# Third feed-forward as products of rounded parts, and the order of small products in two attentions

## The edit

In the third feed-forward every fp32 operand is split into a high part, rounded to `F32R`, and the rest, rounded as well. Each product becomes three: high by high, high by the low of the one, low of the other by high. The low parts of weights, inputs and hidden values lie in place of the fp32 values (`rounded` makes a second name for the same memory). ScalarE rounds the weights and the hidden values, GpSimd subtracts for the low weights, VectorE for the low inputs and hidden values. The jobs go through the first half of the rows, then the second; the down products follow each job one behind and sum up in four banks, and the normalisation of the first half runs inside the second. The last three jobs' down products are ordered by row tile.

In the small attention without rotary positions 36 pieces instead of 24 precede the first maxima, the other 60 are spread evenly over the 24 pairs, and the third group of heads is loaded after all stores. In both, idle products are added: in pairs 19 to 23 of the attention with rotary positions, and in both in the loop's first four and last sixteen steps.

```diff
+    def rounded(self, of, name, shape):
+        return self.nc.alloc_sbuf_tensor_at(name, shape, F32R, offset=self.starts[of])
...
+        if by_halves:
+            self.steps = [step for p in (0, 2) for step in ([(0, p)], [(0, p + 1), (1, p)], [(1, p + 1)])]
...
         for p in range(NT // 2):
-            self.scale(act, 0 if self.last else 1, p)
+            if p >= scaled:
+                self.scale(act, 0 if self.last else 1, p)
...
+    SLOTS_H = 4
+    LATE = NM - SLOTS_H
...
-        hT, silu = sb("hT", [P, NM, T]), sb("silu", [P, 2, 512])
+            return chip.placed(mem, "l2f_" + n, shape, dt, w.side)
+        g_high, u_high, dn_high = (sb(n, shape, F32R) for n, shape in
+                                   (("g_high", [P, KC, INTER]), ("u_high", [P, KC, INTER]), ("dn_high", [P, NM, D])))
+        g_low, u_low, dn_low = (chip.rounded("l2f_" + n, f"l2f_{n}_low", shape) for n, shape in
+                                (("g", [P, KC, INTER]), ("u", [P, KC, INTER]), ("dn", [P, NM, D])))
+        hid, hid_high = sb("hid", [P, SLOTS_H, 512]), sb("hid_high", [P, SLOTS_H, 512], F32R)
+        hid_low = chip.rounded("l2f_hid", "l2f_hid_low", [P, SLOTS_H, 512])
+        y_low = chip.rounded("yT", "l2f_y_low", [P, KC, T])
+        f_r = chip.rounded("f", "l2f_y_high", [P, NT, D])
...
+        norms = stage_norms(chip, (s_f, b_f), lambda t: chip.f[:, t, :], lambda t: t, by_halves=True)
+        jobs = [(h, m) for h in range(2) for m in range(NM)]
...
+        def y_high(h, c):
+            return f_r[:, 4 * h:4 * h + 4, c * P:(c + 1) * P]
...
+        def read_downs(n):
+            return n + 1 if n < NM - 1 else n
...
+                def gate_up(n):
+                    h, m = jobs[n]
+                    M = rows_of(m)
+                    if n >= 2:
+                        pe.wait_ge(s_h, n - 1)
+                    for k, (w_high, w_low) in enumerate(((g_high, g_low), (u_high, u_low))):
+                        for part in range(3):
+                            for c in range(KC):
+                                if part == 0:
+                                    if c == 0 and h == 0:
+                                        wait_w_high(pe, m, k)
+                                    if m == 0 and k == 0:
+                                        wait_y_high(pe, h, c)
+                                elif part == 1 and m == 0 and k == 0:
+                                    pe.wait_ge(s_yl, 4 * h + c + 1)
+                                elif part == 2 and c == 0 and h == 0:
+                                    pe.wait_ge(s_wl, 3 * m + k + 1)
+                                mm = nc.tensor.matmul(ps[0:M, 2 * (n % 2) + k, :],
+                                                      (w_low if part == 2 else w_high)[:, c, cols_of(m)],
+                                                      y_part(y_low, h, c) if part == 1 else y_high(h, c),
+                                                      start=part == 0 and c == 0, stop=part == 2 and c == KC - 1)
                     mm.then_inc(s_g, 1)
-                pe.wait_ge(s_d, 32)
-                pe.wait_ge(s_h, len(jobs))
-                for t in range(NT):
-                    if t >= 2:
-                        pe.wait_ge(s_f, b_f + t - 1)
-                    for m in range(NM):
-                        M = P if m < FULL else REST
-                        mm = nc.tensor.matmul(ps[:, 6 + t % 2, :], hT[0:M, m, t * P:(t + 1) * P], dn[0:M, m, :],
-                                              start=m == 0, stop=m == NM - 1)
+                def down(n, t):
+                    h, m = jobs[n]
+                    M = rows_of(m)
+                    q = slice(t * P, (t + 1) * P)
+                    for part, (a, b) in enumerate(((hid_high, dn_high), (hid_high, dn_low), (hid_low, dn_high))):
+                        mm = nc.tensor.matmul(ps[:, 4 + t, :], a[0:M, n % SLOTS_H, q], b[0:M, m, :],
+                                              start=m == 0 and part == 0, stop=m == NM - 1 and part == 2)
+                    return mm
+                def all_down(n):
+                    h, m = jobs[n]
+                    pe.wait_ge(s_hl, n + 1)
+                    if h == 0:
+                        pe.wait_ge(s_wl, 3 * m + 3)
+                    for t in range(4):
+                        if h == 1 and m == 0:
+                            pe.wait_ge(s_f, b_f + t + 1)
+                        mm = down(n, t)
+                        if m == NM - 1:
+                            mm.then_inc(s_row, 1)
+                    if m < NM - 1:
+                        mm.then_inc(s_dn, 1)
+                for n in range(2 * NM):
+                    gate_up(n)
+                    if 0 < n <= NM + LATE:
+                        all_down(n - 1)
+                all_down(NM + LATE)
+                for t in range(4):
+                    for n in range(NM + LATE + 1, 2 * NM):
+                        pe.wait_ge(s_hl, n + 1)
+                        mm = down(n, t)
                     mm.then_inc(s_row, 1)
                 norms.tensor(pe)
...
+                def cast_y(h, c):
+                    nc.scalar.copy(y_high(h, c), y_part(yT, h, c).rearrange("p (t q) -> p t q", q=P)).then_inc(s_ya, 1)
+                def cast_w(m):
+                    for k in range(3):
+                        if m or k:
+                            wait_loaded(act, m, k)
+                            nc.scalar.copy(weight(m, k, 1), weight(m, k, 0)).then_inc(s_wh, 1)
+                for c in (0, 2, 3):
+                    cast_y(0, c)
+                cast_w(0)
+                cast_w(1)
                 act.wait_ge(s_s, 48)
-                for n, (m, h) in enumerate(jobs):
-                    M = P if m < FULL else REST
+                for n, (h, m) in enumerate(jobs):
+                    M = rows_of(m)
                     act.wait_ge(s_g, n + 1)
-                    if n >= 2:
-                        act.wait_ge(s_h, n - 1)
-                    nc.scalar.activation(silu[0:M, n % 2, :], ps[0:M, 2 * (n % 3), :], ACT.Silu,
+                    if n >= SLOTS_H:
+                        if n - SLOTS_H == NM - 1:
+                            act.wait_ge(s_row, b_row + 4)
+                        else:
+                            act.wait_ge(s_dn, read_downs(n - SLOTS_H))
+                    nc.scalar.activation(hid[0:M, n % SLOTS_H, :], ps[0:M, 2 * (n % 2), :], ACT.Silu,
                                          scale=sc[0:M, 0:1]).then_inc(s_silu, 1)
-                norms.scalar(act)
+                    if n + 2 < NM:
+                        cast_w(n + 2)
+                    if NM - 5 <= n < NM - 1:
+                        cast_y(1, n - NM + 5)
+                    act.wait_ge(s_h, n + 1)
+                    nc.scalar.copy(hid_high[0:M, n % SLOTS_H, :], hid[0:M, n % SLOTS_H, :]).then_inc(s_hh, 1)
+                    if n in (NM + 5, NM + 6):
+                        norms.scale(act, 1, n - NM - 5)
+                norms.scalar(act, scaled=2)
...
+                def low_y(h, c):
+                    wait_y_high(dve, h, c)
+                    nc.vector.tensor_tensor(y_part(y_low, h, c).rearrange("p (t q) -> p t q", q=P),
+                                            y_part(yT, h, c).rearrange("p (t q) -> p t q", q=P),
+                                            y_high(h, c), ALU.subtract).then_inc(s_yl, 1)
+                def row_out(t):
+                    dve.wait_ge(s_row, b_row + t + 1)
+                    nc.vector.tensor_scalar(chip.f[:, t, :], ps[:, 4 + t % 4, :], sc[:, 2:3], None,
+                                            ALU.mult).then_inc(s_f, 1)
+                wait_loaded(dve, 0, 0)
+                nc.vector.tensor_copy(weight(0, 0, 1), weight(0, 0, 0)).then_inc(s_yd, 1)
+                nc.vector.tensor_copy(y_high(0, 1), y_part(yT, 0, 1).rearrange("p (t q) -> p t q", q=P)).then_inc(s_yd, 1)
+                for c in range(KC):
+                    low_y(0, c)
                 dve.wait_ge(s_s, 48)
-                for n, (m, h) in enumerate(jobs):
-                    M = P if m < FULL else REST
+                for n, (h, m) in enumerate(jobs):
+                    M = rows_of(m)
+                    slot = hid[0:M, n % SLOTS_H, :]
                     dve.wait_ge(s_silu, n + 1)
-                    nc.vector.scalar_tensor_tensor(out=hT[0:M, m, 512 * h:512 * h + 512],
-                                                   in0=ps[0:M, 2 * (n % 3) + 1, :], scalar=sc[0:M, 1:2],
-                                                   in1=silu[0:M, n % 2, :], op0=ALU.mult,
-                                                   op1=ALU.mult).then_inc(s_h, 1)
-                for t in range(NT):
-                    dve.wait_ge(s_row, b_row + t + 1)
-                    nc.vector.tensor_scalar(chip.f[:, t, :], ps[:, 6 + t % 2, :], sc[:, 2:3], None,
-                                            ALU.mult).then_inc(s_f, 1)
```

(144 more changed lines are left out.)

## What the kernel has to compute

```python
def _silu(x):
    return jax.nn.silu(x)

# third feed-forward, as the kernel computes it: y is [1024, 512], INTER = 1376
hidden = _silu(gate_scale * (y @ gate_w.T)) * (up_scale * (y @ up_w.T))
out = down_scale * (hidden @ down_w.T)

# attention of layers 1 and 2, for each head
probs = jax.nn.softmax(scores / sqrt(16), axis=-1)
out = probs @ v

# behind each of them
x = x + _layernorm(out)
y = _layernorm(x)
```

## Baseline

| | |
|---|---|
| median of three runs | 2464.71 us |
| profiled execution, its own time | 2451.58 us |
| its span | 2449.8 us |
| TensorE busy | 2207.0 us (90%) |
| VectorE busy | 1495.8 us (61%) |
| ScalarE busy | 1276.5 us (52%) |
| GpSimd busy | 596.0 us (24%) |

### Profiler output for the unedited kernel

The page is one execution under the profiler, slowest core; times in us unless marked ns, Lnnn a source line. Parts: engine busy times, 40 slices in busy tenths (PEclk is TensorE's granted clock), DMA queues, the critical chain, the costliest instruction groups (busy, mean ns, idle before and its releaser), DMA issues. The chain is left out here.

```text
span 2449.8 us, 34913 instructions
## 1 busy us (share of the span) xinstructions
PE 2207.0 (90%) x12768; PEld 1290.9 (53%) x12768; DVE 1495.8 (61%) x2176; ACT 1276.5 (52%) x2133; POOL 596.0 (24%) x496
## 2 busy tenths in 40 slices
PE   5797999999999799999999959799999999999877
PEld 4565777777777575444444334234444444444443
DVE  2575777777777434579999754359999821113253
ACT  4464667776777421248888842038888842100321
POOL 1464666666666301130000013000000000001210
PEclk9898999999999899989999979899999999999888
DMA  2782111111111321140010010601121030000010
GB/s 77 235 251 65 53 57 55 56 56 52 59 53 48 111 78 45 55 107 21 21 40 21 2 69 22 167 26 27 27 45 36 2 139 20 0 0 0 0 31 35
DMA packets 82920, 138.72 MB, mean 57 GB/s; under 512 B 31201, under 2 KB 41185, under 8 KB 82802
## 3 DMA queue, kind: packets, MB, share of 16 engines
q1 hardware_dynamic: 82802, 137.11, 19.1%
HBM read 95.65 MB, written 41.03 MB: 56 GB/s over the span
## 5 line engine op out<-in xcount | busy, mean ns | idle before, releaser
L2379 POOL TENSOR_TENSOR l0a_p_low<-yT,l0a_p_high 128x1024 fp32r<-128x1024 f32 (+7 forms) x256 | 389.1, 1538 | 237.7 <-ACT l0a_p_high L2403 236.0
L198 POOL TENSOR_TENSOR applied<-prepared,neghalf 128x2 f32<-128x2 f32 x64 | 50.6, 791 | 1384.3 <-DVE prepared L160 1384.3
L1656 DVE TENSOR_REDUCE l2a_mx<-ps 128x2 f32<-128x1024 f32 x256 | 310.4, 1224 | 56.2 <-PE ps L1470 55.5
L1656 DVE TENSOR_REDUCE l1a_mx<-ps 128x2 f32<-128x1024 f32 x256 | 310.0, 1224 | 38.4 <-PE ps L1470 37.6
L1611 ACT ACTIVATE l1a_prob<-ps 128x512 f32<-128x512 f32 x512 | 278.3, 596 | 66.5 <-PE ps L1489 47.8
L1611 ACT ACTIVATE l2a_prob<-ps 128x512 f32<-128x512 f32 x512 | 278.3, 596 | 62.9 <-PE ps L1489 43.0
L2441 DVE TENSOR_REDUCE l0a_mx<-ps 128x1 f32<-128x512 f32 (+3 forms) x384 | 206.3, 551 | 76.2 <-PE ps L2284 55.2
L2456 DVE TENSOR_TENSOR yT<-ps,l0a_mrows 128x1024 f32<-128x1024 f32 (+7 forms) x256 | 192.9, 754 | 88.5 <-PE ps L2308 80.8
L2397 ACT ACTIVATE yT<-yT 128x1024 f32<-128x1024 f32 (+7 forms) x256 | 175.1, 684 | 116.9 <-DVE yT L2456 116.9
L2403 ACT CAST l0a_p_high<-yT 128x1024 fp32r<-128x1024 f32 (+7 forms) x256 | 172.5, 674 | 14.3
L2284 PE MATMUL ps<-l0a_k_high,l0a_q_high 128*128 128x512 f32 (+3 forms) x384 | 143.0, 387 | 35.3 <-DVE l0a_mx L2441 23.7
(11 more groups left out here) (306 smaller groups left out, 3929.7 us busy)
## 6 DMA issues: line engine op xcount, KB each, us to landing
l0a_q<-l0a_q SPq DMA_DIRECT2D x32, 512.0 KB, 3.3
l0q_woh<-in_l0a_wo SPq DMA_DIRECT2D x16, 512.0 KB, 4.9
l0a_q<-f SPq DMA_DIRECT2D x32, 256.0 KB, 4.7
l0a_q<-l0q_q_pe SPq DMA_DIRECT2D x32, 256.0 KB, 3.7
l0a_recip_rows<-l0a_recip_row SPq DMA_DIRECT2D x32, 256.0 KB, 3.4
l0a_o<-l0a_o_pair SPq DMA_DIRECT2D x16, 512.0 KB, 2.8
yT<-l0a_o SPq DMA_DIRECT2D x16, 512.0 KB, 3.3
l2a_k<-l2a_k_parts SPq DMA_DIRECT2D x16, 256.0 KB, 4.4
```

Source lines behind the costliest of these rows:

```text
L1656: nc.vector.tensor_reduce(mx[:, u % 2, :, p, t, c], banks(("pair", m)), AX.X, ALU.max).then_inc(s_red, 1)
L2379: nc.gpsimd.tensor_tensor(p_low[:, j % 4, P * j:T], prob[:, j % 4, P * j:T], p_high[:, j % 4, P * j:T], ALU.subtract).then_inc(s_pl, 1)
```

## Forecast, written ahead of the run

TensorE was taken to set the pace in the third feed-forward; 43 us there, 6 from the second attention's order and 8 from the clock, less 2 for idle products, made 55 us, so 2411 us, range 2399 to 2430.

## Measured

Faster: a run takes 2.3% less time than it did.

The changed kernel took 2408.73 us, median of four runs (2406.83 to 2411.77), against 2464.74 us for the kernel before (four runs, 2463.24 to 2470.21). The ratio is 0.977 with a 95% interval of 0.9741 to 0.9799: faster by about 56 us. The profiled execution took 2407.87 us, its span 2406.1 us.

The account below looks back on a forecast made before the run.

Parts of the forecast that it names:

- the 43 forecast: Third feed-forward: net about 43 us less, from 47 us on the products, two things given back and a gap gone.
- 8 less 2: Idle products in both small attentions: about 4 us won in each in the first steps, 2 us lost in the last.
- The products: Third feed-forward: 264 fp32 products become three each, three in 0.68 us; 180 us in place of 227, 47 us less.
- the other engines would hide the rounding: Third feed-forward: rounding on ScalarE, VectorE and GpSimd, under 5 us of work for any in a job of about 8 us.
- the way to a slower kernel that the forecast named: Feed-forward chain not hidden, 22 jobs with 3 us bare each, nothing won in attentions: about 2485 us; chance of slower 0.03.
- The start of the feed-forward: Third feed-forward: the first products wait for rounded inputs, 2 to 3 us given back.
- The end of the feed-forward: Third feed-forward: last four row tiles end about 2 us apart, more normalisation lies bare, about 3 us given back.
- The gap of 1.65 us ahead of the down products: Third feed-forward: the 1.65 us gap ahead of the down products goes.
- The order in the second attention: Second small attention: twelve pieces earlier and a later load fill part of waits of 9.3 and 6.1 us; 6 us less.
- The clock: First steps of both small attentions: eight products take 0.64 instead of 1.08 us if idle products hold the clock; 4 us each.
- The tails: Last steps of the attentions: the idle products may cost 2 us in all.

## Afterwards

### Why the prediction was right

The forecast was 2411 us (2399 to 2430); measured were 2408.7 us, against 2464.7 before. The main cause is the one that was named: in the third feed-forward TensorE sets the pace, and 264 fp32 products of 0.86 us became 792 products of rounded parts at 0.232 us. In the traces the stage went from 244.3 to 207.6 us, 36.8 us less; with the feed-forward changed alone the kernel took 2435.6 us, 30 us less than the kernel before timed beside it. Most of the rest is the clock in the two attentions: with their new order as well, but without the idle products (products that compute nothing and only keep TensorE busy), the kernel took 2431.4 us, and with them 2408.7.

That the sum came within 3 us is in part luck. The feed-forward gave 6 us less than the 43 forecast by the traces, and 13 less by the timed medians; the new order gave less than its 6; the idle products gave 22.6 us net where 8 less 2 were forecast.

- The products. Three in 0.68 us were forecast, 47 us less in all. The pace was right to 2.5%: behind the start 768 products took 178.47 us, 0.232 us each instead of 0.227, which cost 4.3 us. That the other engines would hide the rounding held: TensorE was busy for 178.22 of these 178.47 us, and VectorE, the busiest of the others, for 60.71. So the way to a slower kernel that the forecast named, a bare chain of 3 us in each of 22 jobs, did not occur (its terms add up to some 2488 us rather than the 2485 given).
- The start of the feed-forward. Two to three microseconds were forecast, and 6.9 were lost: the first 24 products took 12.45 us, where 5.6 would be their price at that pace. The step that failed did not count that two engines subtract at the same time and slow each other. VectorE's four low inputs took 6.83 us beside GpSimd's low weights, and TensorE, waiting for them, had a mean granted clock of 0.73. With GpSimd held back until they were done they took 2.49 us, the first 24 products 7.65 us at a clock of 1.00, and the kernel 2403.8 us; the 2.1 us that stayed lost are what was forecast. The Trainium skill, page "SBUF — State Buffer", section "Who interferes with whom", says that a VectorE instruction with two inputs in SBUF contends with a GpSimd instruction that reads SBUF; the trace agrees, with 1.7 us for an instruction that takes 0.68 alone.
- The end of the feed-forward. About 3 us more of bare normalisation were forecast; from the last down product to the next layer it is 16.65 us after and was 15.75 before, so 0.9 us. The gap of 1.65 us ahead of the down products went, as forecast.
- The order in the second attention. Six microseconds were forecast for more pieces ahead of the first maxima and a later load. With the old order put back the kernel took 2411.9 us, 3 more, with executions that overlap, and the trace gives the new order 1.7. The step that failed took the waits as filled: two of 9.26 and 6.09 us became one of 11.70 and one of 2.53. The larger part of the long one was a load that stood ahead of the stores in the queue: with that load moved behind the twelfth store the wait was 4.3 us and the kernel took 2403.2 us.
- The clock. Eight microseconds were forecast, four in each attention. That idle products hold the clock there was right. The step that was mis-sized read the price of the slow clock from one execution, in which each loop ran at 1.2 GHz for some 10 us. That execution was among the fastest of the kernel before; when it was profiled again, the first loop stayed at 1.2 GHz for some 37 us, and the two loops together took 19 us more than after. The executions of before ran from 2445.6 to 2477.2 us in all, the four of the change from 2406.8 to 2411.8. Without the idle products in the last five pairs ahead of the first attention's loop alone the kernel took 2423.8 us, 15 more. Those in the loop's first four steps were not timed alone; in the second attention the clock fell in every profile without them and in none with them.
- The tails. The idle products of the last sixteen steps cost 0.22 us a step at the full clock, 32 steps in all, so some 7 us and not the 2 of the forecast. Leaving them out gave 2408.7 us all the same, with more scatter; in the profiled execution the clock then fell in the tail of the second attention, where a step took 1.73 us instead of 1.42.

What stays open: why the loop stays at the low clock for 11 us in one execution and 37 in another was not tried. The feed-forward's stage is 36.8 us shorter in the traces, but its change alone gave 30 us by the timed medians; this difference of 7 us is not explained. It lies within the scatter of executions, in which the untouched layers ahead differ by up to 7 us from profile to profile.

### What to carry to other kernels

Price a stretch at a low granted clock from several executions, or at least compare the profiled execution's own time with the timed runs: a profile that is 13 us faster than its median is telling you that a stage varies. Here a loop that entered at the low clock stayed there for 11 to 43 us, so idle products in the gaps ahead of it paid: five pairs of them were worth 15 us. In the last steps they gained nothing: 128 columns a step and none gave the same 2408.7 us, and 64 columns took nearly as long a step as 128 and lost the clock. When a rounding or subtraction is handed to GpSimd while VectorE has the same kind of work on the path, let the one that the path waits for go first; and keep bulk loads that nobody needs yet behind the stores that someone waits for.

### What was not expected of the hardware

- A TensorE that is busy by its records can stay at half clock: 12.00 of 12.00 us busy at a granted clock of 0.50, between 1095 and 1107 us in the kernel without idle products in the pairs. The Trainium skill, page "TensorE: Matmul & The Clock Gate", section "What's actually happening", calls the throttled state the default and has activity release it. The start of the changed feed-forward agrees, with a mean granted clock of 0.73 in its first 12.45 us and 1.00 in the 178.47 us of dense products behind; but in the attention's loop the records alone would not have told when the rise comes, and the measurement decides.
- Idle products at 1.2 GHz are a cost of their own: a tail step at the low clock took 2.35 us with idle products of 64 columns and 1.73 without any.
- The price of sharing between VectorE and GpSimd is not a few per cent: side by side a subtraction took 1.7 us against 0.68 alone on VectorE, and 1.71 against 1.27 us on GpSimd.
